# Gathers ahead of scatters in layer 0 of a two-layer graph network on one core

**Profile.** The page is one execution under the profiler, slowest core; times in us unless marked ns, Lnnn a source line. Parts: engine busy times, 40 slices in busy tenths (PEclk is TensorE's granted clock), DMA queues, the critical chain, the costliest instruction groups (busy, mean ns, idle before and its releaser), DMA issues.

```text
span 5300.5 us, 201837 instructions
## 1 busy us (share of the span) xinstructions
PE 4312.6 (81%) x71174; PEld 3573.6 (67%) x71174; DVE 3673.2 (69%) x6083; ACT 3325.8 (63%) x13887; POOL 3803.4 (72%) x3727
## 2 busy tenths in 40 slices
PE   1277777777777777777777758999999999999999
PEld 1267777777677777676767656777777777777775
DVE  8788888888888888888888854444444444444443
ACT  5498988999899989888989832333333333333332
POOL 4277777777777777777777747777777777777774
PEclk8699898888899889989998969999999999999999
DMA  1343344444344433323323325444444444444443
GB/s 65 130 116 113 115 115 115 109 114 115 113 114 116 110 88 84 81 82 85 85 81 85 86 74 128 111 111 112 111 112 111 111 111 111 112 111 112 112 111 78
DMA packets 530594, 550.73 MB, mean 104 GB/s; under 512 B 121200, under 2 KB 492048, under 8 KB 529527
## 3 DMA queue, kind: packets, MB, share of 16 engines
q1 hardware_dynamic: 369093, 430.11, 27.8%
q0 software_dynamic: 116800, 94.44, 9.0%
q10 hardware_dynamic: 44640, 25.42, 1.8%
HBM read 457.36 MB, written 92.22 MB: 104 GB/s over the span
## 4 chain that ended last, share of the span: by engine, by line
PE 40%; ACT 24%; POOL 16%; issue 11%; DMA 3%; DVE 3%; ACTq 2%; SPq 0%; POOLq 0%; DVEq 0%
POOL slot_attributes L657 12%; ACT xres L786 12%; PE ps L1598 9%; PE ps L1609 7%; ACT ea L796 7%; PE ps L1591 5%; PE ps L1595 4%; ACT cells_more L786 3%; POOL g L620 3%; PE ps L1482 3%; PE ps L1491 2%; PE ps L1577 2%; PE ps L1484 2%; DMA slot_attributes<-g,stage_slot 2%; DVE ea L937 2%
## 5 line engine op out<-in xcount | busy, mean ns | idle before, releaser
L620 POOL DMA_INDIRECT g<-table,stage x2100 | 2080.0, 990 | 808.4 <-issue 565.3
L657 POOL DMA_INDIRECT slot_attributes<-g,stage_slot x1550 | 1620.0, 1045 | 493.3 <-issue 465.2
L786 ACT ACTIVATE xres<-xres,quad 128x98 f32<-128x98 bf16 x4160 | 1179.7, 447 | 0.1
L1533 PE MATMUL ps<-rows 128*64 128x64 f32 x20384 | 871.3, 239 | 193.4 <-DVE rows L1191 192.9
L796 ACT ACTIVATE ea<-ps,rows 128x64 f32<-128x64 f32 x4368 | 986.6, 369 | 38.1 <-PE ps L1533 36.1
L866 ACT ACTIVATE relw<-ps 128x448 f32<-128x448 f32 x434 | 237.1, 546 | 1219.3 <-PE ps L1598 1110.7
L1533 PEld LDWEIGHTS ps<-rows 128*64 128x64 f32 x20384 | 779.5, 151 | 246.4 <-DVE rows L1191 229.7
L1544 PE MATMUL ps<-rel_b,ea 128*64 128x112 f32 x8736 | 681.3, 284 | 262.5 <-ACT ea L796 259.8
L1544 PEld LDWEIGHTS ps<-rel_b,ea 128*64 128x64 f32 x8736 | 544.2, 149 | 323.5 <-ACT ea L796 313.2
L904 DVE TENSOR_TENSOR rel_b<-ps,rows 128x784 f32<-128x784 f32 x728 | 701.8, 964 | 31.9 <-PE ps L1544 30.8
L1598 PEld LDWEIGHTS ps<-rows 128*64 128x64 f32 x12152 | 425.7, 137 | 242.7 <-issue 222.2
(11 more groups left out here) (196 smaller groups left out, 6459.9 us busy)
## 6 DMA issues: line engine op xcount, KB each, us to landing
rows<-cell_rows SPq DMA_DIRECT2D x1162, 224.0 KB
slot_attributes<-g SPq DMA_DIRECT2D x62, 784.0 KB
relw<-slot_attributes SPq DMA_DIRECT2D x434, 112.0 KB
g<-table,stage POOLq DMA_INDIRECT x2100
ea<-in_edge_attr_dram SPq DMA_DIRECT2D x315, 80.0 KB
g<-in_edge_attr_dram ACTq DMA_DIRECT2D x310, 80.0 KB
slot_attributes<-g,stage_slot POOLq DMA_INDIRECT x1550
table<-rows SPq DMA_DIRECT2D x20, 312.5 KB
```

Of the source, the lines that this page charges most:

```text
L620: nc.gpsimd.indirect_dma_start(out=g[:, s, j, :], out_offset=None, in_=table_dram[L][:, :], in_offset=bass.IndirectOffsetOnAxis(ap=stage[: ...
L657: nc.gpsimd.indirect_dma_start(out=ea_dram[:, :], out_offset=bass.IndirectOffsetOnAxis(ap=stage_slot[:, c:c + 1], axis=0), in_=ea_out[:, u ...
L786: last = nc.scalar.mul(cells_kw[s % RING][:, j, v, :], cell_oh[:, k, :], kv_row[:, v, k:k + 1])
L1533: last = nc.tensor.matmul(found_p(g)[h * POS:(h + 1) * POS, n, :], lo_oh[:, HOT_AT[g], n, h, :], tab[:, h * HALF + g * GT + n, :], start=T ...
```

**Starting point.**

- median of 3 runs: 5307.8 us (5305.5 to 5312.74)
- profiled execution: 5302.82 us, span 5300.5 us
- busy over the span: PE 81%, DVE 69%, ACT 63%, POOL 72%
- window 400 to 1440 us (1040 us of layer 0): PE 803.99, DVE 899.62, ACT 937.55, POOL 796.68 us busy, TensorE clock granted 0.90
- window 3300 to 5200 us (1900 us of layer 1): PE 1856.26, DVE 934.26, ACT 598.45, POOL 1397.74 us busy, clock 1.00
- gathers, `g<-table,stage` L620: x2100, mean 990 ns
- scatters, `slot_attributes<-g,stage_slot` L657: x1550, mean 1045 ns
- address staging, L751: x104, from 237.6 to 3059.1 us

**Reference program.**

```python
h = relu(layernorm(x))
norm = where(degs > 0, rsqrt(degs), 0)[:, None]
msg = (h * norm)[src] * edge_w[:, None]                       # layer 0
x = x + (segment_sum(msg, dst, N) * norm) @ w0.T + b0
h = relu(layernorm(x))
msg = relu(h[src] + edge_attr @ We + be)                      # layer 1
h = h + segment_sum(msg, dst, N)
x = x + relu(h @ W1 + b1) @ W2 + b2
```

**Patch.** In layer 0 POOL takes its two jobs of an iteration in the other order.

```diff
 def first_layer(i, late=False):
+    if within(i, 0, GSEC - 2):
+        gather_section(0, i + 1)
     if within(i, 2, NB + 1):
         scatter_sections(i, late)
-    if within(i, 0, GSEC - 2):
-        gather_section(0, i + 1)
```

**Effect.** New time over old: 1.5032, so slower.

The changed kernel took 7982.09 us (median of 4 runs, 7979.38 to 7984.41) against 5310.27 us of the kernel before (the median with one more run of it): the ratio is 1.5032, with a 95% interval of 1.5006 to 1.5058. The profiled execution's span was 7982.3 us.

The account below looks back on a forecast made before the run. Layer 0 was taken to be bound by a serial chain, POOL's 29.4 us plus ScalarE's 24.8, corrected to a 53.5 us period; 102 x 26.4 = 2,690 us on 5,308 gives 8,000 us, 7,780 to 8,250 in 8 of 10 cases.

Parts of the forecast that it names:

- The mechanism: Layer 0 loop: no work added, but POOL's stretch and ScalarE's stretch no longer overlap; period 54.2 us before the two corrections.
- POOL's stretch: Layer 0, index staging to landed scatters: 1.1 us to first gather, gathers 6.6, scatters 20.4, landing 1.3; 29.4 us.
- ScalarE's stretch: Layer 0, ScalarE's way from address staging to the next index staging: 24.8 us.
- The sum: Layer 0 period 53.5 us against 27.1; 102 x 26.4 = 2,690 us more; 5,308 + 2,690 = 8,000 us.
- the two corrections: Estimates on the layer 0 period: POOL's fewer hiccups save 1 to 2 us, TensorE's lower clock costs 0 to 3 us.
- The other side: Layer 0: index staging runs ahead of POOL, bound stays POOL's 27 us, time 5,300 us; within 0.2% given 1%.

**Why the prediction was right.**

**The mechanism.** The prediction held that the change adds no work but puts two stretches end to end which had run side by side, POOL's gathers and scatters and ScalarE's work of an iteration. That is the main cause: the period of the loop went from 27.4 to 53.4 us. With the scatters behind gathers whose indices ScalarE stages at beat 5, POOL can't begin them until the beat before ScalarE asks for their landing. In the changed kernel ScalarE waited 26.1 us for them in a period of 53.62 us, and POOL 28.2 us for ScalarE's index staging; before, ScalarE's wait was 1.02 us. Two runs show that it is this dependence and not the order of the DMAs. With gathers first, and ScalarE asking for the landing an iteration later at the same place of its loop, the kernel took 5310.9 us, 0.16% over the kernel before. With the old order, and only the wait for the indices ahead of the scatters, it took 7382.0 us, 2,078 of the 2,672 us of the loss; there the five gathers stand outside the chain.

**POOL's stretch.** It was put at 29.4 us from the rows of before, less 1 to 2 us for hiccups: from index staging to the seen landing it took 27.83 us (3052.06 to 3079.89). The longest of the scatters took 1.01 us where it had been 2.23, so the hiccups (DMA issues longer than the usual 0.97 us) did nearly go; one gather of the five still took 1.19 us. The prediction laid them to the company of other work, which no run took apart.

**ScalarE's stretch.** It was put at 24.8 us plus 0 to 3 for the clock; it took 25.79 us (3026.27 to 3052.06). Of the 1 us on top 0.84 us are one wait for TensorE. While TensorE idled its granted clock fell to 0.50, and the first 28 row matmuls behind the gap took 1.76 us, in 102 of 103 iterations; before, they took 1.76 us in 30 of 103 and 1.03 to 1.04 in most of the others. The windows of the changed kernel around one such gap:

```profile
3015.00:3029.00 14.00, 0.00 (x0) 0.00 (x0) 0.00 (x0) 0.82 (x4) 7.74 (x8) 0.50 0.12 28
3029.00:3031.30 2.30, 2.10 (x30) 1.79 (x31) 1.45 (x5) 1.60 (x9) 0.00 (x0) 0.50 0.00 1
...
3035.00:3054.00 19.00, 15.95 (x346) 15.04 (x345) 15.03 (x22) 18.77 (x81) 0.86 (x1) 0.91 0.24 60
```

The columns are start and end, their length, busy us of PE, PEld, DVE, ACT and POOL, granted clock, DMA share, GB/s. With all but 0.93 us of the gap filled by unread matmuls the row matmuls took 1.03 us and the kernel 7889.6 us. The Trainium skill, "TensorE: Matmul & The Clock Gate", Part 1, gives TensorE an effective clock of 1.2 GHz when it has been idle and of 2.4 GHz when it has been busy. The trace agrees: 0.50 in this idle stretch and right behind it, and 1.00 through the added matmuls where the gap was filled.

**The sum.** 53.5 us for a period was forecast and 53.62 measured in the iteration shown. That it fits so closely is in part luck: the two stretches added up to 54.2 us, the middles of the two corrections cancel, and 53.5 was picked below that by judgment. The corrections measured 1.6 us less for POOL and 1.0 us more for ScalarE. One step was loose: the 2,820 us between the first and the last address staging were divided by 104, though 104 stagings have 103 periods between them. The period before is 27.4 us (2821.5 / 103), not 27.1, and after it averages 53.4 (5500.4 / 103). The growth per period was thus 26.0 us and not 26.4, over 103 periods and not 102. The two slips nearly cancel in the product, 2,679 against 2,690 us, and the time came out at 7,982 us where 8,000 was forecast.

**The other side.** The alternative was that ScalarE's staging would run far enough ahead for the order to cost POOL nothing. It couldn't: ScalarE itself stood at the landing of scatters that POOL starts only behind ScalarE's index staging. With the landing asked for one iteration later at the same place, the staging did run ahead in most iterations (POOL waited 39.0 us for it in 2,500 us of the layer, 35.4 before), and there the time was, to 0.16%, that of before.

**What to carry to other kernels.**

When an engine's queue holds two jobs that another engine releases at different moments, put first the one whose release is older. A swap that looks free, since both jobs are there in each iteration, can tie the older job to the younger release; if the releasing engine then waits for the older job in the same iteration, both stretches add up. To price such a swap, list for each wait which iteration's work it asks for, and add up the times along the circle of waits that comes out: here 27.8 us of POOL and 25.8 us of ScalarE made the 53.6 us of a period. The same circle tells the cure, to ask for the landing one iteration later.

**What the runs showed of the hardware beyond that.**

- The length of the last gap in TensorE's work didn't by itself tell at which clock the next matmuls ran. With the idle stretch of the changed kernel filled by 46 unread matmuls, all but some 4 us of it, the 28 row matmuls behind took 1.76 us (half clock) behind a gap of 4.47 us and 1.33 us behind one of 4.48. In the kernel before, they took 1.76 us behind a gap of 2.13 us and 1.04 behind one of 2.43. A mean clock hides this: with those 46 matmuls it was 0.93 over the loop, and yet the 28 took the full 1.76 us in 66 of 103 iterations, and 22 us were won. With 53 matmuls, which leave 0.93 us, all 103 were fast, and some 80 to 90 us were won.
- A lower mean clock costs only where somebody waits. TensorE's mean granted clock was 0.71 over the loop (400 to 5500 us) against 0.90 before (400 to 2900 us), and filling the idle stretch won only 80 to 90 us, against 2,672 us lost in all.
- Fifteen scatters and five gathers in an otherwise quiet stretch went at one per 1.27 us nearly without exception, 25.4 us for the twenty (3053.14 to 3078.54), where in the full loop of before they took 26.9 us (1520.77 to 1547.71).
